# One DMA transpose of 36 tiles a round in place of two of 18, in the first attention of a two-layer kernel

### What does this kernel compute?

```python
# x: [2, 1024, 128]; 16 heads of 64
q, k, v = proj(wq), proj(wk), proj(wv)
scores = einsum('bhqd,bhkd->bhqk', q, k) * 64 ** -0.5
scores = where(causal, scores, -inf)
probs = softmax(scores, axis=-1)
out = einsum('bhqk,bhkd->bhqd', probs, v)
x = layernorm(x + out.reshape(...) @ wo.T)
# then: an int8 layer, a second attention (256 queries a core), a gated feed-forward block
```

### What was edited?

The two transposes of a round become one, issued when the remainders of both heads are written. The slots of the two heads of a round are laid side by side in hl_job and pT_job (2 * (n % 3) + e instead of 3 * e + n % 3), so that one access pattern covers both. There are three semaphores `turned` instead of six; whoever waited for one head's transpose now waits for that of both, and the issue waits for both heads' use of the slot.

```diff
-        turned = [sem(f"turned{slot}") for slot in range(6)]
+        turned = [sem(f"turned{slot}") for slot in range(3)]
...
         def hl_of(n, e):
 
-            return hl_job[:, 3 * e + n % 3, :]
-
-        def turned_of(n, e):
-
-            return turned[3 * e + n % 3]
+            return hl_job[:, 2 * (n % 3) + e, :]
+
+        def turned_of(n):
+
+            return turned[n % 3]
...
                 elif step[0] == "hi":
                     _, n = step
-                    for e in range(2):
-
-                        sp.wait_ge(lo_pool, count_of(n, LITTLE, e))
-                        if n >= 3:
-                            sp.wait_ge(av_done, 2 * (n - 3) + e + 1)
-                        sp.dma_start(pT_job[:, 3 * e + n % 3, :, :], hl_of(n, e), transpose=True).then_inc(turned_of(n, e), 16)
+                    slots = slice(2 * (n % 3), 2 * (n % 3) + 2)
+
+                    sp.wait_ge(lo_pool, count_of(n, LITTLE, 1))
+                    if n >= 3:
+                        sp.wait_ge(av_done, 2 * (n - 3) + 2)
+                    sp.dma_start(pT_job[:, slots, :, :].rearrange("p e t q -> p (e t) q"),
+                                 hl_job[:, slots, :].rearrange("p e n -> p (e n)"), transpose=True).then_inc(turned_of(n), 16)
...
-                pe.wait_ge(turned_of(n, e), 16 * (n // 3 + 1))
+                pe.wait_ge(turned_of(n), 16 * (n // 3 + 1))
...
                             if n >= 3:
 
-                                act.wait_ge(turned_of(n, e), 16 * (n // 3))
+                                act.wait_ge(turned_of(n), 16 * (n // 3))
...
                         if n >= 3:
-                            dve.wait_ge(turned_of(n, e), 16 * (n // 3))
+                            dve.wait_ge(turned_of(n), 16 * (n // 3))
```

More of the change, by code:

```diff
@@ L1031, in values @@
                         k = columns_of(n, size).start // P + j
-                        last = weighted(av_ps[n % 2][:, at:at + D + 1], pT_job[:, 3 * e + n % 3, k, :],
-                                        pT_job[:, 3 * e + n % 3, 9 + k, :], v_all[:, h, j, :], j == 0, j == m)
+                        last = weighted(av_ps[n % 2][:, at:at + D + 1], pT_job[:, 2 * (n % 3) + e, k, :],
+                                        pT_job[:, 2 * (n % 3) + e, 9 + k, :], v_all[:, h, j, :], j == 0, j == m)
                 last.then_inc(av_done, 1)
```

### Where does the old version spend its time?

One profiled execution on the slowest core, in us unless ns is written; L12 is line 12 of the kernel. 1 busy time (PEld: TensorE's weight loads), 2 busy tenths in 40 slices (PEclk: granted clock), 3 DMA queues, 4 the chain that ended last, 5 costly groups with the idle time before them and its releaser, 6 DMA issues.

```text
span 371.5 us, 10531 instructions; the slowest of 8 cores (366.4 to 371.5 us)
## 1 busy us (share of the span) xinstructions
PE 314.8 (85%) x3897; PEld 253.7 (68%) x3897; DVE 293.0 (79%) x773; ACT 282.2 (76%) x422; POOL 232.6 (63%) x205
## 2 busy tenths in 40 slices
PE   7778777989888889897988999877879999989892
PEld 6555556767667667676767898745547777789792
DVE  2988885897988689898897836898887999955943
ACT  2668786999899699998999834255779999964832
POOL 3158784789697869999899950110499998810000
PEclk9999987999999899999999999998999999999997
DMA  6355999799999999999999993004597999950000
GB/s 179 72 69 132 215 170 228 164 226 194 201 188 223 202 214 190 216 226 204 221 227 224 178 197 102 2 1 127 188 168 171 203 200 183 161 114 2 0 2 14
DMA packets 210034, 57.54 MB, mean 155 GB/s; under 512 B 199488, under 2 KB 208576, under 8 KB 209984
## 3 DMA queue, kind: packets, MB, share of 16 engines
q1 hardware_dynamic: 209456, 56.61, 81.8%
q10 hardware_dynamic: 528, 0.26, 0.2%
HBM read 7.97 MB, written 0.13 MB: 22 GB/s over the span
## 4 chain that ended last, share of the span: by engine, by line
PE 41%; DVE 19%; ACT 17%; issue 9%; DMA 7%; POOL 6%; DVEq 0%; POOLq 0%; ACTq 0%
DMA pT_job<-hl_job 7%; PE big L1002 7%; POOL hl_job L755 5%; ACT p_job L1236 4%; PE av L1009 3%; PE small L1002 3%; PE small L802 3%; ACT hl_job L1234 2%; PE av L1010 2%; PE av L1011 2%; DVE q_lo L1285 2%; PE big L1055 2%; ACT probs L1245 2%; DVE v_all L1328 2%; DVE k_lo L1314 2%
## 5 line engine op out<-in xcount | busy, mean ns | idle before, releaser
L755 POOL TENSOR_TENSOR hl_job<-p_job,hl_job 128x128 f16<-128x128 f32 (+7 forms) x128 | 160.5, 1289 | 33.1 <-DVE hl_job L1517 24.3
L1236 ACT ACTIVATE p_job<-p_job,neg_max 128x128 f32<-128x128 f32 (+7 forms) x128 | 91.9, 764 | 1.2 <-DVE neg_max L1386 1.2
L1386 DVE CUSTOM_DVE_ANT_0 p_job<-big,mask 128x1024 f32<-128x1024 f32 (+3 forms) x64 | 64.8, 1019 | 10.5 <-PE big L1002 7.8
L1009 PEld LDWEIGHTS av<-v_all,pT_job 128*128 128x128 f16 x576 | 53.1, 97 | 19.1 <-issue 16.5
L1009 PE MATMUL av<-v_all,pT_job 128*128 128x65 f16 x576 | 60.6, 195 | 6.6 <-DMA pT_job<-hl_job 6.0
L1234 ACT ACTIVATE hl_job<-p_job,neg_max 128x768 f16<-128x768 f32 (+3 forms) x60 | 58.6, 977 | 9.5 <-DVE neg_max L1386 5.8
L1010 PE MATMUL av<-v_all,pT_job 128*128 128x64 f16 x576 | 60.4, 196 | 0.0
L1011 PE MATMUL av<-v_all,pT_job 128*128 128x65 f16 x576 | 60.2, 194 | 0.0
L1011 PEld LDWEIGHTS av<-v_all,pT_job 128*128 128x128 f16 x576 | 53.9, 100 | 0.0
L1010 PEld LDWEIGHTS av<-v_all,pT_job 128*128 128x128 f16 x576 | 53.7, 98 | 0.1
L776 POOL TENSOR_TENSOR hl_two<-probs,hl_two 128x1024 f16<-128x1024 f32 (+1 forms) x28 | 46.2, 1657 | 3.3 <-ACT probs L1245 1.8
(11 more groups left out here) (346 smaller groups left out, 859.5 us busy)
## 6 DMA issues: line engine op xcount, KB each, us to landing
h_nat<-in_L_ffn_h_w SPq DMA_DIRECT2D x2, 1024.0 KB, 10.0
w_qk<-in_L_attn_Wqkv_w SPq DMA_DIRECT2D x3, 512.0 KB, 7.4
pT_job<-hl_job SPq DMA_TRANSPOSE x64, 4.9
w_nat<-in_L_ffn_w_w SPq DMA_DIRECT2D x3, 256.0 KB, 6.6
w_vo<-in_L_attn_wv SPq DMA_DIRECT2D x1, 512.0 KB, 7.5
w_vo<-in_L_attn_wo SPq DMA_DIRECT2D x1, 512.0 KB, 5.0
w_vo<-in_L_attn_Wo_w SPq DMA_DIRECT2D x1, 512.0 KB, 3.8
pT_two<-hl_two SPq DMA_TRANSPOSE x28, 3.9
```

Of the source, the lines that this page charges most:

```text
L755: nc.gpsimd.tensor_tensor(hl_of(n, e)[:, WIDTH + columns.start:WIDTH + columns.stop], p_of(n, e)[:, columns], hl_of(n, e)[:, columns], ALU ...
L1009: mm(out, ph, v[:, 0:D + 1], start=start, stop=False)
L1236: nc.scalar.activation(place, place, ACT.Exp, scale=-1.0, bias=bias).then_inc(exp_done, 1)
L1386: nc.vector.tensor_tensor_reduce(out=p_of(n, e)[:, columns], in0=(big, small)[size][e][:, 0:keys], in1=mask[:, S - keys:S], scale=-SCALE, ...
```

### How long did it take before?

| | |
|---|---|
| time, median of 3 runs | 375.53 us (374.28 to 377.31) |
| profiled execution | 373.3 us |
| its span, slowest core (7) | 371.5 us (all cores 366.4 to 371.5) |
| busy: PE, DVE, ACT, POOL | 85%, 79%, 76%, 63% of the span |
| DMA queue 1 | 81.8% of 16 engines' span, 56.61 MB |
| chain that ended last | PE 41%, DVE 19%, ACT 17%, issue 9%, DMA 7%, POOL 6% |
| of which pT_job<-hl_job (DMA) | 7% |

### What did the forecast say?

No engine was saturated alone; ScalarE, TensorE and the transposes ran nearly in step, the transposes close to the limit. Four late rounds cost 8 us, over half given back, leaving +3 us: 378.5 us, range 370 to 387 us.

### What happened to the run time?

Change in run time: +1.1%.

The changed kernel took 381.39 us (median of 5 runs), the kernel before 376.63 us beside it: 1.0111 times the time, with a 95% interval from 1.0064 to 1.0158. Here and in the experiments the slower runs of a kernel (here the one of 396.82 us, with one die at a lower granted clock) are left out of the ratios and intervals but count in the medians, so that a median can lie above its ratio. The ratio is the better measure: 1.1% of 376.63 us is 4.2 us.

The account below looks back on a forecast made before the run.

Parts of the forecast that it names:

- The main cause: First attention: the first head's data are released with the second's, so ScalarE would stand about 2.0 us in the round shown.
- The sizes of one transfer: SyncE's queue, first attention: one transpose of 36 tiles holds it about 4.9 us and lands about 7.3 us after it begins.
- Four more late rounds: First attention's 32 rounds: four late rounds priced at 2 us each, 8 us in all.
- more than half given back: TensorE and ScalarE overlap the waits with other work and later slack returns over half of 8 us, leaving +3 us.
- most of the 32 rounds have slack: First attention: only 6 of 64 transpose issues made TensorE wait before, so most rounds were taken to have slack.
- I count no gain from one issue less a round: Transpose issues on SyncE: no gain counted, since the rows show none apart from gaps under 0.1 us.
- The rival: Transposes: fixed issue cost or mutual hindrance; 36 tiles in 4 us, 6.0 us waiting lost, 370 us; faster by over 1%: 0.22.

### Why was the prediction right, and the term it missed?

The forecast was 378.5 us in a range from 370 to 387, slower by about 0.8%; the kernel took 381.39 us, and 1.0111 times the kernel beside it. On the 375.53 us that the forecast started from that would be 379.7 us.

**The main cause was named, and the runs show it.** One semaphore now stands for both heads of a round, so the first head's data and slot are held until the second head's have landed. The forecast said so and put the delay at 2.0 us. The traces show head 0's landing 2.32 us later (5.92 to 8.24 us after its probabilities are ready) and head 1's 0.36 us earlier. With two transfers issued as before, and only the waits joined (TensorE, ScalarE and VectorE wait for both heads), the kernel took 378.8 us against 374.1 us: 1.0112 times, against 1.0111 of the change. The common release alone is enough for the whole loss.

**The sizes of one transfer held.** 4.9 us of the queue (twice 2.45 us) and 7.3 us to the landing were forecast for 36 tiles; medians of 4.68 and 7.6 us were measured. From the two landings, 4.9 us for 18 tiles and 7.6 us for 36, an estimate of the part that does not grow with the tiles is 2 x 4.9 - 7.6 = 2.2 us. The Trainium skill, DMA: Bandwidth & Descriptors, section "Anatomy of one DMA — SWDGE (gpsimd) path", gives about 2.0 us as the fixed part of a DMA, mostly its completion, for the path through GpSimd; the estimate from these traces is of that size for transposes issued by SyncE. Before, an issue held the queue 2.45 us and landed after 4.9, so the second transfer was already under way while the first completed, and one such part less could save little.

**The sum was right although its parts were not, and that is luck.** Four more late rounds at 2 us, 8 us, with more than half given back, made +3 us. In the traces the landings that held an engine up went from 7 to 15 a core, eight more and not four. The time in which TensorE or ScalarE or both stood for one grew from 6.5 to 17.3 us a core, 10.8 us and not 8, which is 1.35 us for each landing more and not 2. (Taken apart, TensorE's waits grew by 9.7 us and ScalarE's by 6.8, but they mostly overlap: of the 65 landings on the eight cores that ScalarE stood for, TensorE stood for 63 too.) Of the 10.8 us some 4.2 are left in the result, so that "more than half" given back did hold. The slack was thinner than "most of the 32 rounds have slack" says: in rounds 3 to 27 of all cores before the change, TensorE took head 0's data 2.0 us after their landing on average, and ScalarE wrote its slot again 2.7 us after it. The later landing takes 2.3 us, and in 126 of these 200 rounds TensorE had less than that.

**The failed step: "I count no gain from one issue less a round".** The single transfer does gain. With both heads joined and two transfers that are issued only when both heads are ready, the kernel took 384.2 us, 1.0256 times the kernel before; with one transfer in their place, which is the change, it is 1.0111. The one transfer lands both heads 0.66 us earlier (8.24 against 8.90 us after head 0 is ready). It did not come out as a gain because the change also holds the first head's issue back until the second head is ready, which the forecast named but did not price: added to the joined waits with two transfers, this late start took the time from 1.0112 to 1.0256 times the kernel before, and the landing of both heads from 8.14 to 8.90 us. The late start and the single transfer nearly cancel (8.14 to 8.24 us), and the common release is what remains. The late start without the joined waits cost less, 1.0055 times (376.4 against 374.1 us).

**The rival** (36 tiles in 4 us, both heads a microsecond earlier, 370 us) did not come: the median hold was 4.68 us. A small part of its reason is there, as one issue of 36 tiles holds the queue 0.2 us less than two of 18 (4.68 against 4.9 us). Whether a fixed cost is saved or two transfers hinder each other was not separated, and 0.36 us on head 1's landing is all that it gave against the kernel before.

**Either wait would have done.** With TensorE's wait alone joined the kernel took 1.0131 times the kernel before (1.0054 to 1.0209), with ScalarE's and VectorE's alone 1.0128 times (1.0051 to 1.0205): within their intervals the same as joined on both. The two costs don't add. Why each of them brings the whole loss is not shown. A reading from the order of the program is that both hang on the same landing and feed the same cycle of rounds: values late hold TensorE's next scores back, a slot written late holds the next remainder and transpose back.

The granted clock is not needed to explain the loss. With the waits joined alone, the median core of cores 0 to 3 took 372.7 us at a granted clock of 0.993 in the profiled execution, and before the change 368.7 us at 0.991: 1.1% longer at no lower clock. In the changed kernel the medians of the two dies were 0.984 and 0.989 against 0.991 and 0.989 before; what part of its time that had was not separated.

### What carries over to other kernels?

Where two transfers feed consumers at different times, joining them holds the first consumer until the second's data are there too. Compare that delay with the slack of the first consumer, and with its spread over the rounds rather than its mean (here 2.3 us against a mean of 2.0 us for TensorE and 2.7 us for ScalarE). Look at every wait on the semaphore, since relaxing one of two may bring nothing back: here each alone cost 1.3%.

The Trainium skill, DMA: Bandwidth & Descriptors, section "Bandwidth", advises to batch DMAs to 1 MiB or more, from a table of transfers out of HBM. By that rule the change, which makes one transfer of 1.1 MiB (36 tiles of 32 KiB) of two of 0.56 MiB, should gain. The transfer by itself did (7.38 us from issue to landing on average, against 7.59 us for two of which neither may start earlier, and 1.4% of the kernel's time), but the kernel lost 1.1%, because everyone who waits is let go only when the whole batch has landed. Time a batch from when its first input is ready to when its first consumer is let go, not by the transfer.

### What did the runs show that was not expected?

- Two transposes of 18 tiles that are issued only when both heads are ready land both heads 8.90 us after the first is ready, one of 36 tiles 8.24 us. Part of that is the queue, which still holds the round before: with two transfers the first issue began 0.54 us after it could (1.31 less 0.77), with one 0.09 us.
- The costs of single parts do not tell the cost of both. The common release on TensorE's side (1.3%) and on ScalarE's (1.3%) made 1.1% together. The common release (1.1%) and the late start (0.55%) made 2.6% together, which points the other way, though the intervals are too wide to exclude that these two simply add.
